# A mixture-of-experts and attention block: steps in fixed places per load, and attention's first two batches prepared beside the experts

**Trace summary.** One profiled execution on the slowest core, in us unless ns is written; L12 is line 12 of the kernel. 1 busy time (PEld: TensorE's weight loads), 2 busy tenths in 40 slices (PEclk: granted clock), 3 DMA queues, 4 the chain that ended last, 5 costly groups with the idle time before them and its releaser, 6 DMA issues.

```text
span 801.6 us, 14693 instructions
## 1 busy us (share of the span) xinstructions
PE 635.3 (79%) x4966; PEld 475.5 (59%) x4966; DVE 436.2 (54%) x1115; ACT 397.4 (50%) x926; POOL 301.9 (38%) x311
## 2 busy tenths in 40 slices
PE   4327989999995779899889998686789999999300
PEld 4326879999993235455445554344578898999300
DVE  3734572222333998988898888765356422233211
ACT  0333583444442168767767787575347544444100
POOL 5017543556501743034000000100755175774574
PEclk9999999999996579999999999875799999999755
DMA  7164695888853635345433343005269788887322
GB/s 241 31 194 109 176 284 171 238 210 247 238 153 113 180 119 169 95 134 166 127 93 125 124 126 95 3 27 190 52 193 252 208 228 226 240 236 232 103 79 62
DMA packets 114747, 126.03 MB, mean 157 GB/s; under 512 B 12464, under 2 KB 96944, under 8 KB 114416
## 3 DMA queue, kind: packets, MB, share of 16 engines
q1 hardware_dynamic: 88688, 98.05, 40.7%
q0 software_dynamic: 9088, 18.63, 9.7%
q10 hardware_dynamic: 16896, 8.39, 3.5%
HBM read 89.37 MB, written 35.39 MB: 156 GB/s over the span
## 4 chain that ended last, share of the span: by engine, by line
PE 53%; DVE 18%; ACT 9%; POOL 6%; issue 6%; DMA 5%; SPq 1%; ACTq 1%; POOLq 0%; DVEq 0%
PE banks L624 11%; PE banks L607 8%; PE banks L602 8%; PE banks L612 8%; DVE mx L917 6%; PE banks L823 6%; POOL rows L541 5%; ACT xn L482 3%; ACT PT L837 3%; PE banks L592 2%; PE banks L442 2%; DMA routed_rows<-xn 2%; ACT oT L890 2%; PE banks L796 2%; PE banks L753 1%
## 5 line engine op out<-in xcount | busy, mean ns | idle before, releaser
L521 POOL DMA_INDIRECT xe<-routed_rows,idx x156 | 150.9, 968 | 196.1 <-DMA routed_rows<-xn 79.9
L917 DVE TENSOR_REDUCE mx<-banks 128x2 f32<-128x512 f32 x256 | 162.4, 683 | 10.6 <-PE banks L798 9.1
L541 POOL DMA_INDIRECT rows<-slots_out,slot x128 | 123.6, 966 | 92.2 <-issue 26.9
L837 ACT ACTIVATE PT<-banks 128x512 f32<-128x512 f32 x256 | 140.4, 603 | 34.6 <-PE banks L809 32.5
L675 DVE TENSOR_TENSOR hidT<-banks,act 96x256 f32<-96x256 f32 (+1 forms) x92 | 35.0, 380 | 217.8 <-ACT act L657 217.2
L624 PE MATMUL banks<-WR,hidT 128*128 128x128 f32 x936 | 120.7, 276 | 1.1 <-ACT ye L665 1.1
L624 PEld LDWEIGHTS banks<-WR,hidT 128*128 128x128 f32 x936 | 113.0, 193 | 3.6 <-issue 1.4
L492 POOL TENSOR_TENSOR rough<-var,half_power 128x16 f32<-128x16 f32 (+1 forms) x8 | 18.4, 2295 | 202.8 <-DVE var L258 202.8
L607 PE MATMUL banks<-xeT,WR 128*96 128x256 f32 (+1 forms) x368 | 85.7, 356 | 9.1 <-DVE hidT L675 9.1
L602 PE MATMUL banks<-xeT,WR 128*128 128x256 f32 (+1 forms) x368 | 88.9, 365 | 4.9 <-issue 3.7
L612 PE MATMUL banks<-xeT,WR 128*128 128x256 f32 (+1 forms) x368 | 85.0, 354 | 0.0
(11 more groups left out here) (155 smaller groups left out, 850.0 us busy)
## 6 DMA issues: line engine op xcount, KB each, us to landing
WR<-in_experts SPq DMA_DIRECT2D x92, 544.0 KB, 4.7
stacks<-split SPq DMA_DIRECT2D x32, 384.0 KB
slots_out<-ye SPq DMA_DIRECT2D x156, 64.0 KB
routed_rows<-xn ACTq DMA_DIRECT2D x32, 256.0 KB, 5.1
QS<-stacks SPq DMA_DIRECT2D x64, 112.0 KB
KS<-stacks SPq DMA_DIRECT2D x64, 112.0 KB
xe<-routed_rows,idx POOLq DMA_INDIRECT x156, 4.8
rows<-in_xt SPq DMA_DIRECT2D x2, 1024.0 KB, 9.1
```

What stands on the lines that cost most here:

```text
L521: eng.indirect_dma_start(xe[:, i % XR, a, :], None, routed_rows[h], bass.IndirectOffsetOnAxis(ap=idx[h][:, tile:tile + 1], axis=0))\
L541: eng.indirect_dma_start(rows[:, k, t, :], None, slots_out[h], bass.IndirectOffsetOnAxis(ap=slot[h][:, k, t:t + 1], axis=0))\
L837: eng.activation(PT[:, u % 4, 1 - k].rearrange("p t n -> p (t n)"), PS[f % 3], ACT.Exp, scale=scale).then_inc(s_exp2, 1)
L917: eng.tensor_reduce(mx[:, :, e, pair], MAXIMA[f % 3][:, :].rearrange("p (q n) -> p q n", q=2), AX.X, ALU.max).then_inc(s_max, 1)
```

**Starting point.**

| | before |
|---|---|
| median of 3 runs | 805.62 us (804.11 to 807.43) |
| profiled execution: time, span | 803.38 us, 801.6 us |
| busy: PE, DVE, ACT, POOL | 635.3, 436.2, 397.4, 301.9 us |
| chain that ended last | PE 53%, DVE 18%, ACT 9%, POOL 6%, issue 6%, DMA 5% |

**Computes.**

```python
x = x + 0.5 * ffn(layernorm(x));  x = x + attention(layernorm(x));  x = x + 0.5 * ffn(layernorm(x))

# ffn(x), tokens flattened to 4096 rows
scores = softmax(x @ gate_w.T);  sel = top_k(scores + expert_bias, 2)
routed = x[token_idx] * top_scores_sorted[:, None]          # sorted by expert
h = silu(routed @ w1[e]) * (routed @ w3[e])                 # per expert e
out = zeros.at[token_idx].add(h @ w2[e])
# attention(x)
attn = softmax(q @ k.T / sqrt(8));  out = (attn @ v) @ Wo.T
```

**Modification.**

- Head: X's first half is fetched in two parts and its statistics start before the constants land. The gate and the turned x are fetched on the ACT queue; the raw logits wait for the gate alone. ScalarE runs the exponent of the first routing before it copies the second half's logits. SyncE issues the first stores of routed rows, ScalarE none of them. The one-hots are made in two halves of the slots.
- Side steps: tables give the number of routing steps after each load for each engine, in both layers. The second half's norm sums are taken by VectorE before the first load, and GpSimd's root for them stands behind the fourth gather. GpSimd's gathers go by counts per load; 22 instead of 16 of the first half's 32 results are gathered before attention.
- Attention's batches 0 and 1 are prepared in loads 30 to 38 of the first layer, in bank 7, and batch 0's maxima are taken in loads 38 to 45, between the up and down products and after them; `split` is doubled. Attention starts at n = -1 with batch 2's preparation and batch 1's maxima. Results are finished in chunks of four tiles.

Core of the diff (helpers that only took over existing code, with the bank as an argument, are left out):

```diff
-        split = sb("split", [P, 2, 3, SEQ], BF16)
+        split = [sb(f"split{w}", [P, 2, 3, SEQ], BF16) for w in range(2)]
...
-                if t % 4 == 3:
+                if t % 4 == 3 and g > 0:
                     eng.wait_ge(s_xr, KT * g + i + 1)
-                    eng.dma_start(routed_rows[h].rearrange("(t p) d -> p t d", p=P)[:, i - 3:i + 1, :],
-                                  xn[:, t - 3:t + 1, :]).then_inc(s_xn[t // 4], 16)
-                yield
+                    rows_store(eng, h, i)
+                yield
+
+        def rows_store(eng, h, i):
+
+            t = i % TH
+            eng.dma_start(routed_rows[h].rearrange("(t p) d -> p t d", p=P)[:, i - 3:i + 1, :],
+                          xn[:, t - 3:t + 1, :]).then_inc(s_xn[t // 4], 16)
...
+        def largest(eng, f):
+
+            pair, e = f // 2 % PAIRS, f % 2
+            eng.wait_ge(s_s, f + 1)
+            eng.tensor_reduce(mx[:, :, e, pair], maxima_bank(f)[:, :].rearrange("p (q n) -> p q n", q=2),
+                              AX.X, ALU.max).then_inc(s_max, 1)
+
+        def maxima_bank(f):
+            return PS[7] if f < 2 * PAIRS else MAXIMA[f % 3]
...
+        def prologue_tensor(eng):
+
+            for m in range(2):
+                if m == 0:
+                    eng.wait_ge(s_wa, 64)
+                    eng.wait_ge(s_vzero, 14)
+                    eng.wait_ge(s_lgread, 2 * HALVES)
+                else:
+                    eng.wait_ge(s_ve, m)
+                eng.wait_ge(s_xa, 2 * (m + 1))
+                turn_normed(eng, m, PS[7])
+                yield
+                queries_keys(eng, m, PS[7])
+                yield
+                value_rows(eng, m, PS[7])
+                yield
+            eng.wait_ge(s_ve, 2)
+            for f in range(2 * PAIRS):
+                for _ in largest_scores(eng, (0, f // 2), f % 2):
+                    pass
+                yield
+
+        def prologue_scalar(eng):
+
+            for m in range(2):
+                copy_turned(eng, m, PS[7])
+                yield
+                split_high(eng, m, PS[7])
+                yield
+                split_middle(eng, m)
+                copy_values(eng, m, PS[7])
+                yield
+
+        def prologue_vector(eng):
+
+            normed_pair(eng, 0)
+            yield
+            for m in range(2):
+                if m == 0:
+                    normed_pair(eng, 1)
+                split_rest(eng, m, PS[7])
+                yield
+                split_low(eng, m)
+                yield
+            for f in range(2 * PAIRS):
+                largest(eng, f)
+                yield
+
+        def prologue_sync(eng):
+
+            split_out(eng, 0)
+            yield
+            stack(eng, 0, 0)
+            yield
+            split_out(eng, 1)
+            yield
+            stack(eng, 0, 1)
+            yield
+            for c in range(2):
+                stack(eng, 1, c)
...
-            wait(eng, s_max, f - 2)
+            wait(eng, s_max, f if f < 2 * PAIRS else max(f - 2, 2 * PAIRS))
...
+            for j in range(2 * NL):
+                wait(eng, s_xt, g * NL + j + 1)
+                for load, n, c in roots:
+                    if j == load:
+                        root_gpsimd(eng, n, 0, tiles_of_chunks(c))
+                for _ in range(first(j)):
                     next(ins, None)
-                if j >= NL + 3:
-                    for _ in range(1 + (g > 0) * (i % 2)):
-                        if wanted:
-                            next(outs)
-                            wanted -= 1
...
-        def early(g):
-
-            return lambda i: 5 if g * NL <= i < (g + 1) * NL else 0
+                for _ in range(second(j)):
+                    next(more, None)
+                for _ in range(results(j)):
+                    next(outs, None)
+            for _ in more:
+                pass
+            return outs
...
+        VECTOR = (15, 0, 3, 3, 3, 15, 3, 3, 3, 2, 1, 1, 1, 19, 0, 1)
+        SCALAR = (0, 17, 0, 0, 0, 0, 24, 3, 4, 3, 3, 4, 3, 3, 4, 2)
+        TENSOR = (0, 0, 0, 0, 0, 39, 0, 0, 0, 0, 0, 33, 0, 2)
+
+        AHEAD_TENSOR = 10 * (0,) + (1, 1, 0, 0, 0) + 8 * (1,)
+        AHEAD_TENSOR_MID = 10 * (0,) + (1, 1, 1, 1, 0) + 8 * (1,)
+        AHEAD_SCALAR = 10 * (0,) + (1, 1, 0, 0)
+        AHEAD_SCALAR_MID = 10 * (0,) + (1, 1, 1, 1)
+        AHEAD_VECTOR = 7 * (0,) + (2, 2, 3, 1, 1, 1, 1, 0) + 8 * (2,)
+        FINISH_VECTOR = 18 * (0,) + (1, 1, 1, 1, 2)
...
-            sp.dma_start(X[:, 0:TH, :], xv[:, 0:TH, :]).then_inc(s_x[0], 16)
+            for part, c in enumerate((slice(0, TH // 2), slice(TH // 2, TH))):
+                sp.dma_start(X[:, c, :], xv[:, c, :]).then_inc(s_x[part], 16)
             sp.dma_start(CT[:], consts).then_inc(s_const, 16)
-            turned_x = rows[:].rearrange("p k t d -> p (k t d)")
-            half = TH * P
-            sp.dma_start(turned_x[:, 0:half], xt[:, 0:half]).then_inc(s_xtr[0], 16)
-            sp.dma_start(GATE[:], gate).then_inc(s_const, 16)
             sp.dma_start(BIAS[:], bias.partition_broadcast(P)).then_inc(s_const, 16)
-            sp.dma_start(X[:, TH:TILES, :], xv[:, TH:TILES, :]).then_inc(s_x[1], 16)
-            sp.dma_start(turned_x[:, half:], xt[:, half:]).then_inc(s_xtr[1], 16)
+            sp.dma_start(X[:, TH:TILES, :], xv[:, TH:TILES, :]).then_inc(s_x[2], 16)
             for w, a in ((WQ, wq), (WK, wk), (WV, wv), (WO, wo)):
                 sp.dma_start(w[:], a).then_inc(s_wa, 16)
+            for i in range(3, KT, 4):
+                sp.wait_ge(s_xr, i + 1)
+                rows_store(sp, 0, i)
             ov = out.rearrange("(t p) d -> p t d", p=P)
-            expert_sync(sp, 0, HALVES * NL)
+            expert_sync(sp, 0, HALVES * NL, (prologue_sync(sp), in_loads(NL + 14, 6), -1))
...
+            outs = expert_gpsimd(pool, 0, 1, 12, spread((0, 14, 2)),
+                                 spread((16, NL + 3, 2), (NL + 6, NL + 14, 1), (NL + 14, NL + 20, 2)),
+                                 spread((NL + 3, NL + 5, 3), (NL + 5, NL + 6, 2), (NL + 6, NL + 14, 1),
+                                        (NL + 20, 2 * NL, 2)),
+                                 ((NL + 9, 2, 0), (2 * NL - 1, 3, 1)))
+            for n in range(KT // 2 + 6, KT):
+                wait(pool, s_max, 2 * (n - KT // 2) + 4)
+                next(outs)
+                if n == 3 * KT // 4 + 3:
+                    root_gpsimd(pool, 4, 0, tiles_of_chunks(2))
+            root_gpsimd(pool, 5, 0, tiles_of_chunks(3))
...
+            act.dma_start(GATE[:], gate).then_inc(s_gate, 16)
+            act.dma_start(turned_x[:, 0:half], xt[:, 0:half]).then_inc(s_xtr[0], 16)
+            act.dma_start(turned_x[:, half:], xt[:, half:]).then_inc(s_xtr[1], 16)
             act.wait_ge(s_lg, 1)
             act.copy(raw[:, 0:EXPERTS * (TH + 1)], PS[7][:, 0:EXPERTS * (TH + 1)]).then_inc(s_lge, 1)
+            side = route_scalar(act, 0)
+            for _ in range(17):
+                next(side)
             act.wait_ge(s_lg, 2)
             act.copy(raw[:, EXPERTS * (TH + 1):], PS[0][:, 0:EXPERTS * TH]).then_inc(s_lge, 1)
-            for _ in route_scalar(act, 0):
-                pass
-            expert_scalar(act, 0, HALVES * NL, (route_scalar(act, 1), early(0), NL - 2))
+            for _ in side:
+                pass
+            ahead = prologue_scalar(act)
+            expert_scalar(act, 0, HALVES * NL, (route_scalar(act, 1), by_load(0, SCALAR), NL - 2),
+                          (ahead, by_load(1, AHEAD_SCALAR), -1), between=((ahead, by_load(1, AHEAD_SCALAR_MID), -1),))
...
+            ahead = prologue_tensor(pe)
+            expert_tensor(pe, 0, HALVES * NL, (route_tensor(pe, 1), by_load(0, TENSOR), NL - 2),
+                          (ahead, by_load(1, AHEAD_TENSOR), -1), between=((ahead, by_load(1, AHEAD_TENSOR_MID), -1),))
+            for _ in ahead:
+                pass
...
         def _(dve):
-            dve.wait_ge(s_const, 48)
+            side = route_norm(dve, 0, 0)
+            for part in range(2):
+                dve.wait_ge(s_x[part], 16)
+                next(side)
+                next(side)
+            next(side)
+            next(side)
+            dve.wait_ge(s_const, 32)
             link(dve, dve.tensor_copy(identb[:], ident))
             link(dve, dve.tensor_copy(tokb[:], CT[:, C_TOK:C_IOTA]))
             link(dve, dve.tensor_copy(count[:], CT[:, C_IOTA:C_END].unsqueeze(2).to_broadcast([P, P, KT])))
-            dve.wait_ge(s_x[0], 16)
-            for _ in route_norm(dve, 0, 0):
+            for _ in side:
                 pass
             for _ in route_vector(dve, 0, 0):
                 pass
-            dve.wait_ge(s_x[1], 16)
-            done = finish_group(dve, 0)
+            dve.wait_ge(s_x[2], 16)
+            second = chained(route_norm(dve, 1, 1), route_vector(dve, 1, 1))
+            for _ in range(7):
+                next(second)
+            ahead = chained(finish(dve, 2, 0, 0), prologue_vector(dve))
```

(141 more changed lines are left out.)

142 lines of the change are left out of this document (48 added, 94 removed).

**Forecast.** TensorE bounds layer 1's experts after the side work; nothing bounds the stretch behind, a chain of small steps at half clock. Sum: -8 - 3 - 16 - 35 + 13 + 5 = -44 us, so 762 us, range 745 to 782 us.

**Effect.** Faster: a run takes 3.7% less time than it did.

| | before | after |
|---|---|---|
| median | 803.78 us (797.84 to 807.43, 10 runs) | 773.69 us (770.38 to 777.07, 10 runs) |
| ratio | | 0.9631, 95% interval 0.9602 to 0.966 |
| profiled execution: time, span | 803.38, 801.6 us | 772.94, 771.1 us |

A forecast was written before the change was run, and what follows sets the result against it.

The forecast's parts named there:

- 17 us for the overlap: Attention's preparation and batch 0's maxima moved beside layer 1's last loads: -35 + 13 + 5 us in the forecast's terms.
- The head: Before the first load: half the logit products and an earlier start, about -8 us; eight stores leaving ScalarE, -3 us.
- The second half's norm no longer stalls the first loads: First loads of both layers: half 1's statistics and root, 3.11 and 2.94 us, stop stalling them, about -8 us per layer.
- The transition: Last load to attention's first exponent, near 286 us before: only some 10 us of maxima steps remain, -35 us.
- 13 us more in the loads: PE-bound loads gain 32 products of the maxima, 9 us, and two preparations, about 4 us at full clock: +13 us.
- 5 us given back in attention: Attention's first batches: ten result gathers with finishing beside VectorE-bound work, and a low clock, +5 us.
- The way to a slower kernel: Waits on bank 7 between load products halve the clock, loads stretch by over 50 us, giving 812 us; slower 0.03.

**Why the prediction was right, and which of its terms was not.**

The kernel went from 803.8 to 773.7 us. The forecast was 762 us (from 805.6), within 745 to 782 us: right in direction and range, 44 us forecast and 30 measured. The main cause of the measured gain is not the overlap that the change is named for. It is the placing of the side steps, the second half's routing that runs beside the loads: with these steps put back alone the kernel took 789.7 us, 16.0 us more. With the head put back alone (the first fetches, logits and stores of routed rows) it took 782.4 us, 8.7 us more. With attention's preparation put back behind the experts it took 777.5 us, 3.8 us more, and that isn't clear of the noise: the intervals of the two ratios to the kernel before overlap. Together that is 28.5 of 30.1 us. So the forecast's number is near for its two smaller parts, and the part that it counted highest, 17 us for the overlap, came to about 4 us.

- **The head: 8 us for the logits and 3 us for the stores, 11 us.** Measured 8.7 us by undoing it, 7.1 us between the two traces. The logits left the path, but they were worth less: the routing's first exponent starts at 20.8 instead of 25.8 us, 5.0 us earlier and not 8, since X's fetch now ends last. It lands at 11.9 us, and statistics, GpSimd's root (2.95 us) and VectorE's chain follow without a gap. From that exponent to the first load the path became 2.1 us shorter, not 3: it runs through VectorE's one-hots now, with a first gather of 6.71 us near its end.
- **The second half's norm no longer stalls the first loads: 8 us in each layer.** The size held, 16.0 us by undoing all side steps, but not for that reason alone, so the match of the sum is in part luck. The forecast gave the whole to the norm and nothing to the tables that place the other steps. With the norm ahead and five steps per load the kernel took 781.9 us, so the norm is worth 7.7 us and the placing of the other steps 8.2 us.
- **The transition: 35 us saved.** This is the term that was sized most wrongly. The forecast let attention's first exponent start some 10 us behind the last load, instead of 45 us. Between the last load's copy and the first exponent the two traces have 37.2 and 10.8 us, so 26.4 us. The 10 us left behind was forecast well; the start and the end of the stretch before were not. The forecast put the first exponent at 286 us, because six fell in the window from 280 to 290 us; at half clock they are spread out, and the first starts at 281.1 us. And it let the stretch begin at 241 us, where the last load ends at 243.9 us.
- **13 us more in the loads.** Measured 15.9 us. With only the maxima put back behind the experts the loads became 6.9 us shorter, so the maxima cost 6.9 us and the preparation some 9 us; the forecast had it the other way, 9 and 4 us. The moved products are busy for 13.3 us (8.8 and 4.5 us), as forecast. What it left out are waits: 2.1 us for weights, whose fetches SyncE issues behind the stacks and which land more slowly there, and 2.3 us for the reduction that frees the only bank. These figures do not add up to the 15.9 us, since busy times of TensorE's groups overlap: the loads' own five groups add up to 58.2 us in a stretch of 48.5 us where nothing was moved in.
- **5 us given back in attention.** 6.0 us between the two traces, 7.7 us against the same kernel with the preparation behind the experts. Both causes named are there. VectorE finishes results inside its own bound stretch: with 2.3 us of these additions left out, batches 0 and 1 took 2.2 us less. And the clock was lower, but hardly where the forecast had it, in the first batches: batch 0 has 0.79 with the overlap and 0.77 without, batch 1 has 0.90 and 1.00, with a length that follows VectorE's work. It was lower above all in batches 4 and 7 (mean 0.83 against 1.00), where some 4 us of the 7.7 us stand that VectorE's work doesn't account for. That the clock is their cause is argued, not shown: in the kernel before, batch 7 took 17.8 us at a mean of 0.90, no longer than at 1.00 elsewhere. What the traces have in common is that in batches 1 to 7 the mean clock is below 1.00 only where VectorE has results to finish (37 to 50 instructions; the batches with 28 to 33 are all at 1.00). What tips it in one kernel and not in another stays open.

Summed with measured sizes the overlap is -26.4 + 15.9 + 6.0 = -4.5 us, where the forecast had -35 + 13 + 5 = -17 us. That is 12.5 us less gain. The head is 4 us short by the same two traces, and stretches that the forecast left out give 3.7 us back; so the overlap stands for most of the distance from 44 to 30 us.

The way to a slower kernel that the forecast named, the loads stretched by over 50 us through hand-overs and the clock, came as 15.9 us: the clock stayed at 1.00 through the loads from 180 to 250 us, and TensorE was busy 42 of the last 50 us there.

The maxima used one bank where the kernel before has three. The Trainium skill, Perfetto Trace Analysis, section Matmuls, says that independent groups should rotate through different PSUM banks, so that one is emptied while the next is computed. The trace agrees in kind: TensorE waited 2.3 us for reductions in that one bank. The experts hold the other seven, so a rotation could not be tried there.

**What to carry to other kernels.**

Work moved from an idle stretch into one where an engine is full costs time there, so count the overlap as what the idle stretch loses less what the full one gains, waits for the moved work's banks and fetches included; here 26.4 us out of the transition left 4.5 us. Look for steps that stand in order ahead of a critical engine's input, such as a norm with a root in another engine: putting such steps where the loads can stand them gave 16 us in this kernel at no cost in work, half by the norm and half by spreading the rest. And read the start of a stretch from the first instruction's own time, not from a count in a window.

**What the runs showed of the hardware.**

- TensorE's clock fell to half for part of attention's batch 7 in some of these kernels and not in others, with the same code there: 19.8 us at a mean of 0.83 in the changed kernel, 17.9 us at 1.00 with the preparation behind the experts, 17.8 us at 0.90 in the kernel before. From 383 to 388 us in the changed kernel, inside batch 7, the clock was 0.50. The Trainium skill, TensorE: Matmul & The Clock Gate, section "What's actually happening", gives two states of the clock, 1.2 and 2.4 GHz; the traces agree with the two levels.
- Before the change the clock was at 0.50 from 250 to 280 us with TensorE busy 5.75, 9.05 and 6.63 of each 10 us; a busy share of 91% in one of them is thus no sign of the full clock.
- A store of four tiles of routed rows, the one that the chain of waits goes through, took 5.42 us in layer 1 and 8.08 us in layer 2 of the kernel before, 6.37 us in layer 2 of the changed kernel, and 8.23 us in layer 1 with the head put back. A path that ends on such a store moves by up to 2.8 us with it.
